# Eight experts' output: biases and sum turned ahead of the last expert's output, residual and store in halves

## Time and profile before

| | |
|---|---|
| time, median of 3 runs | 351.29 us (351.08 to 356.2) |
| time of the profiled execution | 350.94 us |
| its span, first to last instruction, slowest core | 349.2 us (core 5) |
| spans of the eight cores | 337.5 to 349.2 us |
| busy: PE, DVE, ACT, POOL | 72%, 68%, 51%, 32% of the span |

### The profile page before, as it was taken

One profiled execution on the slowest core, in us unless ns is written; L12 is line 12 of the kernel. 1 busy time (PEld: TensorE's weight loads), 2 busy tenths in 40 slices (PEclk: granted clock), 3 DMA queues, 4 the chain that ended last, 5 costly groups with the idle time before them and its releaser, 6 DMA issues. The chain is left out here.

```text
span 349.2 us, 4754 instructions; the slowest of 8 cores (337.5 to 349.2 us)
## 1 busy us (share of the span) xinstructions
PE 252.4 (72%) x1522; PEld 192.7 (55%) x1522; DVE 235.8 (68%) x550; ACT 178.2 (51%) x393; POOL 113.3 (32%) x153
## 2 busy tenths in 40 slices
PE   0689956699797985015567275797889369999976
PEld 0689853588686874013132042552479337888854
DVE  4799779877888786973969978721920253876750
ACT  1159850377579778425957381450531116757520
POOL 8781041204355525516634100875000000012130
PEclk9999999999999899556986558558955565999995
DMA  3989732100000000000558742198203200600000
GB/s 101 305 185 144 196 108 65 30 2 0 2 0 3 0 1 0 0 3 1 65 169 282 94 82 41 42 202 184 56 2 39 23 1 2 245 0 0 2 0 30
DMA packets 53892, 23.61 MB, mean 68 GB/s; under 512 B 41284, under 2 KB 49324, under 8 KB 53564
## 3 DMA queue, kind: packets, MB, share of 16 engines
q1 hardware_dynamic: 53580, 23.32, 30.1%
q10 hardware_dynamic: 288, 0.00, 0.0%
HBM read 20.09 MB, written 3.23 MB: 67 GB/s over the span
## 5 line engine op out<-in xcount | busy, mean ns | idle before, releaser
L607 PEld LDWEIGHTS banks<-values,c_t 128*128 128x128 f32 x256 | 34.3, 197 | 12.3 <-DVE c_t L417 8.2
L1550 POOL TENSOR_TENSOR KT<-KT,stage_xt 128x512 f32<-128x512 f32 x7 | 9.0, 1290 | 90.2 <-DVE stage_xt L1582 90.2
L607 PE MATMUL banks<-values,c_t 128*128 128x68 f32 x256 | 33.8, 275 | 5.6 <-DVE c_t L417 5.4
L591 PE MATMUL banks<-q_masked,k_pad 128*128 128x256 f32 x128 | 37.5, 421 | 0.0
L417 DVE TENSOR_TENSOR c_t<-banks,decay 128x512 f32<-128x512 f32 x32 | 21.9, 690 | 10.9 <-PE banks L607 6.5
L1634 ACT ACTIVATE W_raw<-banks,b_cols 128x512 f32<-128x512 f32 x32 | 21.1, 685 | 11.1 <-PE banks L1656 9.5
L591 PEld LDWEIGHTS banks<-q_masked,k_pad 128*128 128x128 f32 x128 | 24.1, 208 | 2.7 <-issue 0.3
L684 ACT ACTIVATE decay<-banks 128x512 f32<-128x512 f32 x32 | 19.0, 597 | 12.2 <-PE banks L598 11.9
L252 POOL TENSOR_TENSOR values<-C,value_mean 64x1024 f32<-64x1024 f32 x8 | 15.5, 1936 | 28.5 <-DVE value_mean L322 27.9
L694 ACT ACTIVATE hsq<-banks 64x128 f32<-64x128 f32 x64 | 17.4, 271 | 11.4 <-PE banks L607 10.8
L562 PE MATMUL banks<-gate_w,C 128*128 128x16 f32 x64 | 14.3, 372 | 11.6 <-DMA C<-in_ctx_t_dram 11.6
(11 more groups left out here) (334 smaller groups left out, 674.9 us busy)
## 6 DMA issues: line engine op xcount, KB each, us to landing
X<-in_x_dram SPq DMA_DIRECT2D x4, 512.0 KB, 9.3
C<-in_ctx_t_dram SPq DMA_DIRECT2D x4, 512.0 KB, 10.0
k_pad<-in_ctx_t_dram SPq DMA_DIRECT2D x4, 512.0 KB, 10.5
C<-in_ctx_v_dram SPq DMA_DIRECT2D x4, 512.0 KB, 8.4
W_raw<-in_W_dram SPq DMA_DIRECT2D x1, 2048.0 KB, 14.0
rel_dram<-C SPq DMA_DIRECT2D x8, 256.0 KB, 3.6
W_raw<-rel_dram SPq DMA_DIRECT2D x8, 256.0 KB, 6.3
C<-weight_dram SPq DMA_DIRECT2D x2, 1024.0 KB, 5.9
```

The source lines that it names most:

```text
L591: ins = pe.matmul(banks[n % SCORE_BANKS].rearrange("p (k c s) -> p k c s", k=MASKS, c=2)[:, :, c, :], m.k_pad[:, 2 * n + c].rearrange("p r ...
L607: ins = pe.matmul(banks[6 + n % 2][:, 4 * W * k:4 * W * (k + 1)], m.c_t[n % 2][:, P * k:P * (k + 1)], tile[:, k], start=True, stop=True)
```

```diff
-    LAST = 0
+    out_bank = (m.ps[0][:, 0:2 * P], m.ps[1][:, 0:2 * P])
...
     def gpsimd(pool):
         for g in range(1):
-            for e in range(1, EXPERTS):
+            for e in range(1, EXPERTS - 1):
                 reach(pool, sm.weighed, 8 * g + e + 1)
                 reach(pool, sm.added, 7 * g + e - 1)
                 pool.tensor_tensor(m.acc[:, :], m.acc[:, :], m.weighted[e % 2][:, :], ALU.add).then_inc(sm.added, 1)
...
-        def residual(g, first=False):
-            reach(dve, sm.out_done, g + 1)
-            if not first:
-                reach(dve, m.out_saved, 16 * g)
-            dve.tensor_tensor(m.x_out, m.ps[0].rearrange("p (j f) -> p j f", f=E), m.X[:, cols(g, GROUP), :],
-                              ALU.add).then_inc(sm.summed, 1)
+        def residual(u):
+            tiles = cols(u, GROUP // 2)
+            dve.wait_ge(sm.out_done, u + 1)
+            dve.tensor_tensor(m.x_out[:, tiles, :], out_bank[u].rearrange("p (j f) -> p j f", f=E), m.X[:, tiles, :], ALU.add).then_inc(sm.summed, 1)
...
-        residual(LAST)
+        for u in range(2):
+            residual(u)
...
-        def turn_out(g):
-            reach(pe, sm.summed, g)
-            reach(pe, sm.rows_in, 16 * g + 16)
-            reach(pe, sm.added, 7 * g + 7)
+        def out_columns(j):
+            return out_bank[j // 2][:, P * (j % 2):P * (j % 2 + 1)]
+
+        def turn_biases():
+            pe.wait_ge(sm.rows_in, 16)
             for j in range(GROUP):
-                tok = slice(P * j, P * (j + 1))
-                pe.matmul(m.ps[0][:, tok], m.weight_t[:, tok], m.b2_sb[:, :], start=True, stop=False)
-                ins = pe.matmul(m.ps[0][:, tok], m.acc[:, tok], m.ident[:, :], start=False, stop=True)
-            ins.then_inc(sm.out_done, 1)
+                pe.matmul(out_columns(j), m.weight_t[:, cols(j, P)], m.b2_sb[:, :], start=j % 2 == 0, stop=False)
+
+        def turn_sums():
+            pe.wait_ge(sm.added, EXPERTS - 2)
+            for j in range(GROUP):
+                pe.matmul(out_columns(j), m.acc[:, cols(j, P)], m.ident[:, :], start=False, stop=False)
+
+        def turn_last():
+            pe.wait_ge(sm.weighed, EXPERTS)
+            for j in range(GROUP):
+                ins = pe.matmul(out_columns(j), m.weighted[(EXPERTS - 1) % 2][:, cols(j, P)], m.ident[:, :], start=False, stop=j % 2 == 1)
+                if j % 2 == 1:
+                    ins.then_inc(sm.out_done, 1)
...
-                if e == 0 and not first:
-                    turn_out(g - 1)
+                if e == EXPERTS - 1:
+                    turn_biases()
                 down(g, e, first)
...
         body(0, True, True)
-        turn_out(LAST)
+        turn_sums()
+        turn_last()
...
-        def save(g):
-            reach(sp, sm.summed, g + 1)
-            sp.dma_start(m.out_tiles[:, cols(g, GROUP), :], m.x_out).then_inc(m.out_saved, 16)
+        def save(u):
+            tiles = cols(u, GROUP // 2)
+            sp.wait_ge(sm.summed, u + 1)
+            sp.dma_start(m.out_tiles[:, tiles, :], m.x_out[:, tiles, :]).then_inc(m.out_saved, 16)
...
-        save(LAST)
-        reach(sp, m.out_saved, 16)
+        for u in range(2):
+            save(u)
+        sp.wait_ge(m.out_saved, 32)
```

More of the change, by code:

```diff
@@ L1577, in weigh @@
                 reach(dve, sm.weight_in[e // 4], 16 * g + 16)
[L1578 to L1581, removed]
+            reach(dve, sm.added, e - 2)
             dve.tensor_tensor(out[:, :], m.ps[4 + e % 2], m.weight_wide[:, e, :], ALU.mult).then_inc(sm.weighed, 1)
-        def residual(g, first=False):
-            reach(dve, sm.out_done, g + 1)
-            if not first:
-                reach(dve, m.out_saved, 16 * g)
-            dve.tensor_tensor(m.x_out, m.ps[0].rearrange("p (j f) -> p j f", f=E), m.X[:, cols(g, GROUP), :],
-                              ALU.add).then_inc(sm.summed, 1)
+        def residual(u):
+            tiles = cols(u, GROUP // 2)
+            dve.wait_ge(sm.out_done, u + 1)
+            dve.tensor_tensor(m.x_out[:, tiles, :], out_bank[u].rearrange("p (j f) -> p j f", f=E), m.X[:, tiles, :], ALU.add).then_inc(sm.summed, 1)
         def body(g, first, last):
@@ L1595, in body @@
                     weigh(g, e - 1)
-                    if e == 2 and not first:
-                        residual(g - 1)
             if not last:
@@ L1707, in load_rows @@
             sp.dma_start(m.weight_t[:, :], m.weight_dram[:, cols(g, 512)]).then_inc(sm.rows_in, 16)
-        def save(g):
-            reach(sp, sm.summed, g + 1)
-            sp.dma_start(m.out_tiles[:, cols(g, GROUP), :], m.x_out).then_inc(m.out_saved, 16)
+        def save(u):
+            tiles = cols(u, GROUP // 2)
+            sp.wait_ge(sm.summed, u + 1)
+            sp.dma_start(m.out_tiles[:, tiles, :], m.x_out[:, tiles, :]).then_inc(m.out_saved, 16)
         def body(g, first, last):
-            if not first:
-                save(g - 1)
-                load_rows(g)
             if not last:
```

## The result

| | before | after |
|---|---|---|
| time, median (lowest to highest) | 351.19 us (350.46 to 356.2) | 345.35 us (344.85 to 346.32) |
| ratio of after to before, 95% interval | | 0.9851 [0.9803, 0.9898] |
| profiled execution: time, span of the slowest core | 350.94, 349.2 us | 345.68, 344.0 us |
| tail of the slowest core | 13.06 us | 7.77 us |
| tail of all eight cores | 11.34 to 13.06 us | 7.70 to 7.79 us |

A forecast was written before the change was run, and what follows sets the result against it. The prediction took the tail after the last down projection as one chain bounding the gain: 4.0 us at the low clock, 5.7 at the high, 5.2 likeliest. 351.3 - 5.2 = 346.1 us, range 344.7 to 347.8.

The forecast's parts named there:

- The addition on GpSimd leaves the chain, and the four biases ahead of the last projection are not hidden: Tail: the last GpSimd addition leaves the chain; the biases delay the projection in full, ending it at 339.3 at low clock.
- Sixteen matmuls before, twelve after, four dropped; the price of one at the high clock estimated at 0.2 us: Turning in the tail: 12 instead of 16 128-column matmuls, at 0.36 us each at the low clock, 0.2 at the high.
- At the low clock the gain would still be 4.0 us: Tail at 0.36 us a matmul: turning ends at 342.1 against 345.8, 3.7 us won, 4.0 with the half residual.
- TensorE keeps the high clock since it no longer idles: Before the turning: without idling TensorE keeps the high clock; turning ends at 340.3, 5.7 us won with the half residual.
- The store takes 2.7 us as before, and two stores might land one behind the other: End of the tail: the store starts when the second half is summed and takes 2.7 us; two stores might follow each other.
- The rival way to no gain: Store: second half-size store lands behind the first; with low-clock bias delay costs over 5 us more, 352 us; no separate chance.
- For the high clock the sum said 5.7 us: Tail: projection ends at 338.6, weighted output ready at 339.4, turning ends at 340.3; with the half residual 5.7 us won.

## Why the prediction was right in its total and wrong in its terms

The time was forecast at 346.1 us (344.7 to 347.8) and came out at 345.35. The main cause of the gain is that the work behind the last expert's product is short: on the slowest core it was a GpSimd addition (1.26 us) and eight matmuls of 0.72 us, and is now four matmuls that take 1.2 us together. From the start of the last product's multiplication to the start of the residual it was 7.90 us and is now 1.49, of which 1.28 us are paid back, as the biases delay that multiplication. By the tail (expert 6's multiplication to the core's end), the slowest core went from 13.06 to 7.77 us, 5.29 less, and the parts measured one by one add up to that:

| part | how measured, by the tail | us |
|---|---|---|
| TensorE's clock stays high | 13.06, against 10.80 with filling matmuls in TensorE's pause of the kernel before | 2.26 on the slowest core (0.54 on the best) |
| expert 7's output is turned, not added by GpSimd first | 9.12 with GpSimd's addition put back into the kernel after, against 7.72 (median of the cores) | 1.40 |
| biases and sums in groups, not in turn | 10.80 to 9.62 when the filled kernel before had them in groups | 1.18 |
| residual and store in halves | 8.40 with them whole, against 7.72 | 0.68 |
| biases ahead of the last projection | 7.72, against 7.56 with them behind it | -0.16 |
| sum | | 5.36 |

The parts were measured on different kernels along the way, and they add up there too: with the pause filled and the matmuls in groups the tail was 9.62 us; halves and biases ahead of the projection make that 9.10 (9.62 - 0.68 + 0.16), and the kernel after with GpSimd's addition put back, which has just these (no filling, but the clock at 1.00 for nearly all of its turning), measured 9.12.

Point by point:

- *The addition on GpSimd leaves the chain, and the four biases ahead of the last projection are not hidden.* Right. With GpSimd's addition put back the tail was 1.40 us longer. The biases delay the projection in full, as was said.
- *Sixteen matmuls before, twelve after, four dropped; the price of one at the high clock estimated at 0.2 us.* Wrong, and the step that failed. The `x16` in the rows of the kernel before counts records, and a 128-column f32 matmul leaves two: four biases and four sums were eight matmuls, and after there are twelve, 24 records. The change adds four matmuls. A pair takes 0.24 to 0.27 us from start to start, and the last four 0.3, where 0.2 was said, so the biases' delay was 1.28 us instead of 0.8, and the second half of the residual ended 5.36 us into the tail instead of 4.6 (340.7 - 336.1). The code would have shown it: `GROUP` is 4, with two matmuls in each turn of the loop.
- *At the low clock the gain would still be 4.0 us.* This rested on that count. In the old order a matmul took 0.415 us at 1.00 and 0.72 at 0.50, 1.74 times as much. At 1.74 to 2 times their measured prices the twelve matmuls would take about 5.5 to 6.3 us, and the turning would end between 343.3 and 344.1 (337.8, where the projection ended before, + 5.5 or 6.3) instead of 342.1: a gain of 1.7 to 2.5 us and the halves' 0.68. It is an estimate from the rows; no run had this clock through the grouped matmuls.
- *TensorE keeps the high clock since it no longer idles.* The outcome is right: 1.00 until TensorE's last matmul on every core, and all eight tails within 0.1 us, where they spread over 1.7 before. That the missing pause was the reason is only partly shown. With GpSimd's addition back TensorE paused for 2.12 us as before, yet most of its four matmuls ran at 1.00; and with the pause of the kernel before filled to 0.37 us the clock still fell 2 us into the alternating matmuls on three of eight cores. The changed kernel is also done sooner: its turning ends 4.9 us into the tail, and on six of the eight cores of the kernel before the clock was still 1.00 then, pause and all (it fell at 5.88 to 6.35 us, on the other two at 4.05). In the changed kernel it fell at 7.4 us or later. How much the missing pause does and how much the early end, no run separates. The Trainium skill ("TensorE: Matmul & The Clock Gate", What's actually happening) says that the clock is gated by how busy the engine has been recently, with two levels; the trace has these two levels, 1.00 and 0.50.
- *Missing: the order of the matmuls.* The kernel before took bias and sum of each tile in turn, the changed one has each kind in a group. That is worth 1.18 us at the high clock, and nothing in the prediction names it. The Trainium skill (same page, Step-by-step: what each phase is for) says that the next tile's weights load while the present matmul runs; in the changed kernel the trace agrees for the sums (the first load starts at 338.80, their first matmul at 339.03, while the projection still runs), and between a bias and a sum in turn it does not (the load starts with its own matmul, 0.415 us from one matmul to the next).
- *The store takes 2.7 us as before, and two stores might land one behind the other.* It took 2.36 for the last half against 2.76 for the whole; this 0.4 us gave back nearly half of the 0.8 us that the count had cost. The rival way to no gain, the second store landing behind the first at a cost of five microseconds, did not happen.

So the total owes something to luck. For the high clock the sum said 5.7 us and the tail measured 5.29; it was cut to 5.2 for a clock that might fall, which it did not. The 0.2 us for a matmul stood beside 0.36 us at the low clock, which is the price of a record and not of a matmul; at the high clock, in the old order, a matmul takes 0.415. That the miss stayed at 0.8 us is owed to the grouped order, which nobody had counted on, and the store gave back nearly half of it.

## What to carry to other kernels

Take the last operand of a sum straight into the accumulation that turns it, while the rest of the sum is turned beside the last multiplication: here that took a pause of 2.2 us, with GpSimd's 1.26 us in it, out of TensorE's work, and 1.40 us net off the tail. Try matmuls with weights of a different shape in groups, not in turn (0.26 against 0.415 us each here), and count matmuls in the code before you price records in a profile. Where the stake is a microsecond or two, compare tails from an event that the change does not touch: the times of these kernels spread by 1 to 6 us from run to run, and the tails of the kernel after by 0.1 among its cores.

## What the runs showed of the hardware that was not expected

- Two kinds of f32 matmul of 128 columns, with weights of 8 x 128 and of 128 x 128, in turn cost 0.415 us each at a granted clock of 1.00, in groups 0.24 to 0.27. Whether neighbours in the order wrote the same PSUM columns made no difference.
- In one execution of the kernel before the clock fell 0.15 us into the turning on one core and 2.4 us into it on another, which made one core's tail 13.06 us and another's 11.34. No kernel with a tail of 9.8 us or less had such a spread.
- Two stores of half the size, issued 0.5 us apart, ended 2.36 us behind the last residual, and one whole store 2.76.
